# A second copy of x in three buffers instead of two, and both reads of x issued in the first slots of a round

## The chip, the cores and the metric

The kernel runs on one core of a Trainium2 chip. The metric is the device time of one execution in microseconds (us); a profile of one execution is read beside it. TensorE's granted clock has two levels, 1.2 and 2.4 GHz; the profile gives it as a share of the upper one (1.00 or 0.50).

## The reference

The input `x` is 32 sequences of 256 tokens with 128 features. It is normalised, and the normalised `xn` goes into an attention block and into a mixture of experts; both are added to `x`.

```python
xn = _layernorm(x, axis=-1)
x = x + _L0_attn_ref(xn, ...) + _L0_ffn_ref(xn, ...)
...
# attention: layer norm, RMS norm, projections, causal convolution of 4 taps, a gated delta rule
S = S * jnp.exp(g_t)[..., None, None]
kv = jnp.einsum('bhk,bhkv->bhv', k_t, S)
delta = (v_t - kv) * b_t[..., None]
S = S + k_t[..., :, None] * delta[..., None, :]
o = jnp.einsum('bhk,bhkv->bhv', q_t, S)
...
x = x + enc
x_out = jax.nn.gelu(h2 @ W2 + b2, approximate=False) + x
...
# experts: 2 shared and 16 routed, the best 4 of these weighted by softmax
act = jax.nn.gelu(up_r, approximate=False) * gate[:, :, None]
routed = jnp.einsum('tre,rhe->th', act, routed_down)
```

So the raw `x` is needed twice: once to be normalised, and once more, much later, for the outermost sum.

## The kernel before

The 32 sequences are cut into 8 groups of 4 sequences, 1024 tokens each. A round `r` (0 to 8) works on two groups at once: group `g = r` is prepared (projections, convolutions, router, the inverse of a triangular matrix for each chunk of 32 tokens), and group `p = r - 1` goes through the delta rule, in 8 chunks `c`, and through 18 steps of the experts' matmuls (`up`, `GELU`, product with the gates, `down`). Round `r` also finishes group `r - 2` (second norm, W2, output). Each engine has its own program, and the order in it is written out by hand; engines meet through semaphores only.

Buffers of `x`. `xin` is one buffer of 512 KB. It is filled for group `g + 1` by `load_next` (through `load`, L422), read by VectorE at chunk 3 of the round (`statistics`, L976) and by ScalarE at chunk 5 (`normalise`). `xres_` holds `x` once more: it is filled by `load_again` (L460), the experts' result is added to it in the next round at chunks 1 and 5 (`add_ffn`, L1156), then in the round after that GpSimd adds the attention (`sums`, L577) and VectorE the output of W2 (`output`, L1209), and `store` (L448) writes it out at slot 11. There are two such buffers, so `load_again(g)` waits for the store of group `g - 2`.

SyncE (SP) issues all DMAs on one queue, in 18 slots `i` a round. `load_behind(r, i)` ends most slots: it waits until VectorE has done the product of that step (L1148), then issues two DMAs of 128 KB that bring the gates for the step four places on (L478). The other DMAs of a round stand ahead of the slot's gates: the router's gates to DRAM (slot 4, L466), the matrix A to DRAM and back in another layout (slot 8, `relayout`, L428 and L432), the store (slot 11), the inverse to DRAM and back (slot 13, `relayout_back`, L437 and L441, four DMAs of 128 KB made of short pieces), and `load_again` at slot 15. `load_next` stands ahead of slot 0.

The end of a round on TensorE (PE) is a stage of its own: when the inverse is back and turned by VectorE (`turn_inverse`, L987), `merge` and `merge_last` run 8 batches of small 32x32 and 16x16 matmuls (64 records of L1326 each), and between them stand the last steps of the experts (L1307, L1455), the RMS norm's sums, the output gates (L1307) and the projection of the attention (L1514). VectorE then takes the last result (`take_inverse`, L993, L996), and the next round's delta rule starts behind it. This stage is called the merging stage below.

Of the kernel before, what the change touches and what calls it, by code (L numbers as in the profile page):

```python
# [24 lines left out]
ALU = mybir.AluOpType  # L25
# [3 lines left out]
P = 128  # L29
T = 256  # L30
SEQ = 4
N = SEQ * T
TILES = N // P
# [97 lines left out]
def build(nc, x, consts, sel_in, wproj_in, wup_in, wdown_in, wo_in, w2_in, router_in, vecs_in, rowb_in,  # L131
          out, scr_a, scr_t):
    groups = x.shape[0] // N
    ctx = ExitStack()
    with ctx:
        def sb(name, shape, dt=F32):
            return ctx.enter_context(nc.sbuf_tensor(name, shape, dt))
# [14 lines left out]
        def tiles(ap):  # L152
            return ap.rearrange("p (t d) -> p t d", d=P)
# [62 lines left out]
        gateT = sb("gateT", [P, P])  # L216
        gates = sb("gates", [P, DEPTH, HALF])
        hid = sb("hid", [P, DEPTH, HALF])
        xres_ = [sb(f"xres{k}", [P, TILES, P]) for k in range(2)]
        ogate = sb("ogate", [P, 2, N])  # L220
        kg = sb("kg", [P, NCH, C])
        qg = sb("qg", [P, NCH, C])
# [25 lines left out]
        h2, x2, gelT, h2T = tiles(lane_m), tiles(lane_t), lane_m, lane_t  # L248
# [45 lines left out]
        y_stored = Signal("y_stored", 16, 1)  # L294
# [5 lines left out]
        xx2_ready = Signal("residual_sum_ready", 1)  # L300
# [62 lines left out]
        def full_of(g, name, *rest):  # L363

            b, n = bank_at[(name, g, *rest)]
            return full[b].sem, n + 1
# [4 lines left out]
        def copied(g, name, *rest):  # L371

            b, n = bank_at[(name, g, *rest)]
            return free[b].sem, n + 2
# [40 lines left out]
        def _(sp):  # L415
# [5 lines left out]
            def load(g):  # L421
                sp.dma_start(xin[:], x[g * N:(g + 1) * N, :].rearrange("(t p) d -> p t d", p=P)) \  # L422
                    .then_inc(x_loaded.sem, 16)
# [20 lines left out]
            def store(p):  # L444
                if p >= 1:
                    sp.wait_ge(y_stored.sem, y_stored.at(p - 1, 16))
                sp.wait_ge(*copied(p, "final", 1))
                sp.dma_start(out[p * N:(p + 1) * N, :].rearrange("(t p) d -> p t d", p=P), xres_[p % 2][:]) \  # L448
                    .then_inc(y_stored.sem, 16)

            def load_next(g):

                sp.wait_ge(*full_of(g, "rms", 1))
                load(g + 1)

            def load_again(g):

                if g >= 2:
                    sp.wait_ge(y_stored.sem, y_stored.at(g - 2, 16))
                sp.dma_start(xres_[g % 2][:], x[g * N:(g + 1) * N, :].rearrange("(t p) d -> p t d", p=P)) \  # L460
                    .then_inc(xres_loaded.sem, 16)

            def store_gate(g):

                sp.wait_ge(*copied(g, "gateT"))
                sp.dma_start(gate_scr[g % 2].rearrange("e t n -> (e t) n"), gateT[:]).then_inc(gate_stored.sem, 16)  # L466
# [23 lines left out]
            def round_(r):  # L490

                p, g = r - 1, r
                if g + 1 < groups:
                    load_next(g)
                for i in range(NSTEPS):
                    if i == 4 and g < groups:
                        store_gate(g)
                        if g == 0:
                            for at_ in range(DEPTH):
                                load_gate(0, at_)  # L500
                    if i == 8 and g < groups:
                        relayout(g)
                    if i == 11 and p >= 1:
                        store(p - 1)
                    if i == 15 and g < groups:
                        load_again(g)
                    if i == 13 and g < groups:
                        relayout_back(g)
                    load_behind(r, i)
# [10 lines left out]
        def _(pool):  # L520
# [49 lines left out]
            def sums(p):  # L570

                if p + 2 < groups:
                    pool.wait_ge(hn_ready.sem, hn_ready.at(p + 2, 1))
                pool.wait_ge(y_evac.sem, y_evac.at(p, 2))
                pool.wait_ge(*copied(p, "enc", 1))
                pool.wait_ge(*copied(p, "enc", 0))
                pool.tensor_tensor(xres_[p % 2][:], x2, xres_[p % 2][:], ALU.add).then_inc(xx2_ready.sem, 1)  # L577

            def norm_scales(g):
                n = [0]  # L580
# [330 lines left out]
        def _(dve):  # L911
# [238 lines left out]
            def add_ffn(p, hf):  # L1150

                four = slice(4 * hf, 4 * hf + 4)
                dve.wait_ge(xres_loaded.sem, xres_loaded.at(p, 16))
                dve.wait_ge(down_done.sem, down_done.at(p, (hf + 1) * BLKS))
                xres = xres_[p % 2]
                dve.tensor_tensor(xres[:, four, :], tiles(ps[:, BANK_Y, :]), xres[:, four, :], ALU.add) \  # L1156
                    .then_inc(y_evac.sem, 1)

# [43 lines left out]
            def output(p):  # L1202

                dve.wait_ge(xx2_ready.sem, xx2_ready.at(p, 1))
                for hf in range(2):
                    four = slice(4 * hf, 4 * hf + 4)
                    dve.wait_ge(*full_of(p, "final", hf))
                    xres = xres_[p % 2]
                    dve.tensor_tensor(xres[:, four, :], tiles(bank(p, "final", hf)), xres[:, four, :], ALU.add) \  # L1209
                        .then_inc(emptied(p, "final", hf), 1)  # L1210

# [471 lines left out]
```

## Time and profile before

| | us |
|---|---|
| median of 3 runs | 1041.12 |
| lowest and highest | 1036.31, 1049.81 |
| the profiled execution, its own time | 1043.82 |
| its span, first to last instruction | 1042.0 |
| mean granted TensorE clock in it | 0.932 |

The span leaves 1.8 us outside it. The profiled execution is 2.7 us (0.26%) above the median. Times of stages below come from this one execution. PE is the matmul part of TensorE, PEld its weight loads, which have records of their own. A row of a stretch begins with its start and end, then its length, then the busy time of PE, PEld, DVE, ACT and POOL with the number of their records (x...), then the granted clock, the busy share of the DMA engines and what they moved in GB/s. "issue" names time in which an engine waited for nothing that the profile shows. The queue q1 holds every DMA that SP issues; q8 brings instructions from memory.

### The profile page before, as it was taken

To read this page: it belongs to the slowest core of one execution; us is meant where nothing else is said; L and a number is where in the kernel's file an instruction comes from. 1 tells how busy PE (TensorE), PEld (TensorE's weight loads), DVE (VectorE), ACT (ScalarE), POOL (GpSimd) and SP (SyncE) were. 2 spreads that over 40 slices of the span, in tenths; PEclk is the share of its full clock that TensorE was granted. 3 is DMA by queue.
4 is the path that set the end of the run, shared out by engine and by line. 5 is a ranking of instruction groups with operands and counts; after the bars stand their busy time and mean duration, and the time that the engine had idled before them with its cause. 6 is when DMAs were issued, how large, how long until landed. Compare 5 with 4: busy or idle time off the path is not lost.

```text
span 1042.0 us, 43085 instructions
## 1 busy us (share of the span) xinstructions
PE 895.4 (86%) x19112; PEld 645.6 (62%) x19456; DVE 742.3 (71%) x1827; ACT 602.6 (58%) x1071; POOL 301.3 (29%) x380
## 2 busy tenths in 40 slices
PE   1677799889999899989998899989989899889864
PEld 1444576666666676666665676667666676667663
DVE  1376567887879787878779577877869586794351
ACT  3655467465846587466946487456946578233422
POOL 1030004331243213342334113341243223241241
PEclk9688889998999999999999999989999899986996
DMA  3015211350125211440145111441125110440100
GB/s 103 20 61 116 73 33 36 94 134 13 33 79 126 69 33 36 124 124 13 33 105 135 33 33 38 124 102 31 33 76 133 44 33 32 107 124 9 37 24 20
DMA packets 116936, 68.37 MB, mean 66 GB/s; under 512 B 71952, under 2 KB 97808, under 8 KB 116752
## 3 DMA queue, kind: packets, MB, share of 16 engines
q1 hardware_dynamic: 116752, 65.62, 23.6%
q8 instruction: 151, 2.47, 1.0%
q14 instruction: 33, 0.27, 0.1%
HBM read 52.49 MB, written 13.11 MB: 63 GB/s over the span
## 4 chain that ended last, share of the span: by engine, by line
PE 54%; DVE 20%; ACT 12%; issue 8%; DMA 4%; POOL 1%; SPq 1%; POOLq 0%; DVEq 0%; ACTq 0%
PE ps L1307 19%; PE ps L1326 19%; PE ps L1455 8%; DVE conv L935 3%; DVE raw L1218 3%; DVE raw L1219 3%; PE ps L1313 3%; PE ps L1514 2%; ACT raw L827 2%; DMA rl<-scratch_a_dram 2%; PE ps L1359 2%; DVE hid L1148 2%; PE ps L1354 1%; ACT conv L648 1%; DMA scratch_a_dram<-raw 1%
## 5 line engine op out<-in xcount | busy, mean ns | idle before, releaser
L1455 PEld LDWEIGHTS ps<-wdown,hid 128*128 128x128 f32 x1152 | 156.3, 204 | 50.1 <-issue 34.7
L1455 PE MATMUL ps<-wdown,hid 128*128 128x128 f32 x1152 | 167.6, 293 | 7.9 <-DVE hid L1148 7.4
L1307 PE MATMUL ps<-xnT,wup 128*128 128x512 f32 x288 | 160.3, 640 | 10.4 <-ACT raw L837 5.8
L552 POOL TENSOR_TENSOR og<-og,ogate 128x128 f32<-128x128 f32 x128 | 91.5, 735 | 143.9 <-DVE og L1179 143.9
L935 DVE SCALAR_TENSOR_TENSOR conv<-raw,vecs,conv 128x1024 f32<-128x1024 f32 x96 | 124.1, 1293 | 9.3 <-ACT conv L648 7.0
L813 ACT ACTIVATE delta<-ps 128x256 f32<-128x256 f32 x64 | 24.3, 379 | 180.1 <-PE ps L1326 180.1
L522 POOL TENSOR_TENSOR omr<-oms,small 128x4 f32<-128x4 f32 x64 | 24.2, 378 | 356.2 <-DVE oms L1172 356.2
L1307 PE MATMUL ps<-hn,wproj 128*128 128x512 f32 x192 | 105.8, 670 | 7.2 <-DVE hn L1067 3.5
L1148 DVE TENSOR_TENSOR hid<-hid,gates 128x512 f32<-128x512 f32 x128 | 91.2, 719 | 11.8 <-ACT hid L800 11.4
L800 ACT ACTIVATE hid<-ps 128x512 f32<-128x512 f32 x144 | 81.0, 597 | 32.0 <-PE ps L1307 31.6
L1319 PEld LDWEIGHTS <-ident_b 128*128 128x128 bf16 x344 | 35.2, 102 | 103.6 <-DVE resid L1161 34.5
L523 POOL TENSOR_TENSOR orr<-omr,small 128x4 f32<-128x4 f32 x64 | 74.1, 1157 | 5.0
L993 DVE TENSOR_TENSOR rl<-rl,ps 128x512 f32<-128x512 f32 x8 | 5.5, 688 | 78.6 <-PE ps L1326 78.6
L1307 PEld LDWEIGHTS ps<-xnT,wup 128*128 128x128 f32 x288 | 45.0, 194 | 24.8 <-ACT raw L837 6.9
L577 POOL TENSOR_TENSOR xres<-raw,xres 128x1024 f32<-128x1024 f32 x8 | 18.8, 2345 | 138.6 <-DVE hn L1067 111.3
L1326 PE MATMUL ps<-delta,kend 32*32 32x64 f32 x2048 | 44.6, 223 | 13.9 <-ACT delta L813 11.0
L1307 PEld LDWEIGHTS ps<-hn,wproj 128*128 128x128 f32 x192 | 35.0, 205 | 34.5 <-issue 25.2
L817 ACT ACTIVATE o<-ps 128x256 f32<-128x256 f32 x64 | 25.2, 393 | 51.9 <-PE ps L1326 51.9
L645 ACT ACTIVATE raw<-ps 128x512 f32<-128x512 f32 x64 | 39.0, 609 | 25.1 <-DVE conv L935 19.5
L1326 PE MATMUL ps<-resid,ttb 32*32 32x64 f32 x2048 | 41.5, 217 | 12.9 <-DVE resid L1161 12.5
L1326 PE MATMUL ps<-state,kg 32*32 32x64 f32 x2048 | 41.9, 218 | 7.4 <-DVE state L1282 7.2
L1167 DVE TENSOR_TENSOR state<-sdec,ps 128x256 f32<-128x256 f32 x64 | 25.4, 396 | 28.7 <-PE ps L1326 28.7
(152 smaller groups left out, 1917.2 us busy)
## 6 DMA issues: line engine op xcount, KB each, us to landing
gates<-scratch_gate_dram SPq DMA_DIRECT2D x256, 128.0 KB, 3.0
xin<-in_x_dram SPq DMA_DIRECT2D x8, 512.0 KB, 4.4
scratch_a_dram<-raw SPq DMA_DIRECT2D x8, 512.0 KB, 3.3
rl<-scratch_a_dram SPq DMA_DIRECT2D x32, 128.0 KB, 3.6
scratch_t_dram<-raw SPq DMA_DIRECT2D x8, 512.0 KB, 3.1
rl<-scratch_t_dram SPq DMA_DIRECT2D x32, 128.0 KB, 3.7
xres<-in_x_dram SPq DMA_DIRECT2D x8, 512.0 KB, 5.3
out_dram<-xres SPq DMA_DIRECT2D x8, 512.0 KB, 3.9
```

What stands on the lines that cost most here:

```text
L523: return pool.tensor_tensor(dst, tmp, k_(K_MHALF).broadcast_to(list(src.shape)), ALU.pow)
L552: ins = pool.tensor_tensor(bchunk(og, v2, c), bchunk(og, v2, c), bchunk(ogate, v2, c), ALU.mult)
L645: act.activation(raw[b4][:, 2 * hf:2 * hf + 2, PAD:PAD + T], bank(g, "qkv", b4, hf).rearrange("p (s t) -> p s t", t=T), ACT.Copy)
L800: act.activation(hid[:, hid_at(p, n), :], bank(p, "up", n), ACT.Gelu).then_inc(emptied(p, "up", n), 1)
L935: ins = dve.scalar_tensor_tensor(out=cv, in0=raw[b4][:, :, i:i + T], scalar=w, in1=cv, op0=ALU.mult, op1=ALU.add)
L1148: dve.tensor_tensor(h, h, gates[:, at_ % DEPTH, :], ALU.mult).then_inc(hid_ready.sem, 1)
L1218: link(dve.tensor_tensor(m, row, col, ALU.mult))
L1219: return dve.tensor_tensor(diag_t[:, :, 0:j + 1, j + 1:HB], diag_t[:, :, 0:j + 1, j + 1:HB], m, ALU.subtract)
L1307: pe.matmul(bank(g, *job), lhs, rhs, start=True, stop=True).then_inc(filled(g, *job), 1)
L1319: pe.ldweights(ident_b[:], tile_position=(0, 0))
L1326: ins = pe.matmul(ps[r, out_bank, lo:lo + width], lhs(r), rhs(r), start=start, stop=stop, skip_group_check=True)
L1455: ins = pe.matmul(ps[:, BANK_Y, t * P:(t + 1) * P], h[:, t * P:(t + 1) * P], wdown[:, m, :], start=(m == 0 and t == 0), stop=(m == BLKS - ...
```

## The change

`xres_` gets a third buffer, and `load_again(g)` waits for the store of group `g - 3`, which was issued a round earlier. `load_again` moves from slot 15 to slot 3 of the same round, and `load_next` from ahead of slot 0 to slot 1. No other engine's program changes but for the buffer's number.

```diff
--- before.py
+++ after.py
@@ -216,7 +216,7 @@
         gateT = sb("gateT", [P, P])
         gates = sb("gates", [P, DEPTH, HALF])
         hid = sb("hid", [P, DEPTH, HALF])
-        xres_ = [sb(f"xres{k}", [P, TILES, P]) for k in range(2)]
+        xres_ = [sb(f"xres{k}", [P, TILES, P]) for k in range(3)]
         ogate = sb("ogate", [P, 2, N])
         kg = sb("kg", [P, NCH, C])
         qg = sb("qg", [P, NCH, C])
@@ -445,7 +445,7 @@
                 if p >= 1:
                     sp.wait_ge(y_stored.sem, y_stored.at(p - 1, 16))
                 sp.wait_ge(*copied(p, "final", 1))
-                sp.dma_start(out[p * N:(p + 1) * N, :].rearrange("(t p) d -> p t d", p=P), xres_[p % 2][:]) \
+                sp.dma_start(out[p * N:(p + 1) * N, :].rearrange("(t p) d -> p t d", p=P), xres_[p % 3][:]) \
                     .then_inc(y_stored.sem, 16)
 
             def load_next(g):
@@ -455,9 +455,9 @@
 
             def load_again(g):
 
-                if g >= 2:
-                    sp.wait_ge(y_stored.sem, y_stored.at(g - 2, 16))
-                sp.dma_start(xres_[g % 2][:], x[g * N:(g + 1) * N, :].rearrange("(t p) d -> p t d", p=P)) \
+                if g >= 3:
+                    sp.wait_ge(y_stored.sem, y_stored.at(g - 3, 16))
+                sp.dma_start(xres_[g % 3][:], x[g * N:(g + 1) * N, :].rearrange("(t p) d -> p t d", p=P)) \
                     .then_inc(xres_loaded.sem, 16)
 
             def store_gate(g):
@@ -490,9 +490,11 @@
             def round_(r):
 
                 p, g = r - 1, r
-                if g + 1 < groups:
-                    load_next(g)
                 for i in range(NSTEPS):
+                    if i == 1 and g + 1 < groups:
+                        load_next(g)
+                    if i == 3 and g < groups:
+                        load_again(g)
                     if i == 4 and g < groups:
                         store_gate(g)
                         if g == 0:
@@ -502,8 +504,6 @@
                         relayout(g)
                     if i == 11 and p >= 1:
                         store(p - 1)
-                    if i == 15 and g < groups:
-                        load_again(g)
                     if i == 13 and g < groups:
                         relayout_back(g)
                     load_behind(r, i)
@@ -574,7 +574,7 @@
                 pool.wait_ge(y_evac.sem, y_evac.at(p, 2))
                 pool.wait_ge(*copied(p, "enc", 1))
                 pool.wait_ge(*copied(p, "enc", 0))
-                pool.tensor_tensor(xres_[p % 2][:], x2, xres_[p % 2][:], ALU.add).then_inc(xx2_ready.sem, 1)
+                pool.tensor_tensor(xres_[p % 3][:], x2, xres_[p % 3][:], ALU.add).then_inc(xx2_ready.sem, 1)
 
             def norm_scales(g):
                 n = [0]
@@ -1152,7 +1152,7 @@
                 four = slice(4 * hf, 4 * hf + 4)
                 dve.wait_ge(xres_loaded.sem, xres_loaded.at(p, 16))
                 dve.wait_ge(down_done.sem, down_done.at(p, (hf + 1) * BLKS))
-                xres = xres_[p % 2]
+                xres = xres_[p % 3]
                 dve.tensor_tensor(xres[:, four, :], tiles(ps[:, BANK_Y, :]), xres[:, four, :], ALU.add) \
                     .then_inc(y_evac.sem, 1)
 
@@ -1205,7 +1205,7 @@
                 for hf in range(2):
                     four = slice(4 * hf, 4 * hf + 4)
                     dve.wait_ge(*full_of(p, "final", hf))
-                    xres = xres_[p % 2]
+                    xres = xres_[p % 3]
                     dve.tensor_tensor(xres[:, four, :], tiles(bank(p, "final", hf)), xres[:, four, :], ALU.add) \
                         .then_inc(emptied(p, "final", hf), 1)
```

SP is the only engine whose order changes. This is its queue from the inverse's way back in one round to the router's gates in the next, before the change; `rl<-scratch_t` is the inverse coming back, `gates` the experts' gates, `xres` and `xin` the two reads of `x`:

```order
L437 DMA scratch_t_dram<-raw 128x1024
L441 DMA rl<-scratch_t_dram 32x32x32 x4
L478 DMA gates<-scratch_gate_dram 64x512 x4
L460 DMA xres<-in_x_dram 128x8x128
L478 DMA gates<-scratch_gate_dram 64x512 x4
L422 DMA xin<-in_x_dram 128x8x128
L478 DMA gates<-scratch_gate_dram 64x512 x8
L466 DMA scratch_gate_dram<-gateT 128x128
```

And after it:

```order
L437 DMA scratch_t_dram<-raw 128x1024
L441 DMA rl<-scratch_t_dram 32x32x32 x4
L478 DMA gates<-scratch_gate_dram 64x512 x10
L422 DMA xin<-in_x_dram 128x8x128
L478 DMA gates<-scratch_gate_dram 64x512 x4
L460 DMA xres<-in_x_dram 128x8x128
L478 DMA gates<-scratch_gate_dram 64x512 x2
L466 DMA scratch_gate_dram<-gateT 128x128
```

The read into `xres` has left the run of gates behind the inverse and stands two slots behind the read into `xin`, which itself stands behind the first gates of the round. In the first round, where no gates are loaded yet, both reads follow the weights; before the change:

```order
L422 DMA xin<-in_x_dram 128x8x128 x2
L466 DMA scratch_gate_dram<-gateT 128x128
L478 DMA gates<-scratch_gate_dram 64x512 x8
L428 DMA scratch_a_dram<-raw 128x1024
L432 DMA rl<-scratch_a_dram 32x32x32 x4
L478 DMA gates<-scratch_gate_dram 64x512 x8
L437 DMA scratch_t_dram<-raw 128x1024
L441 DMA rl<-scratch_t_dram 32x32x32 x4
L478 DMA gates<-scratch_gate_dram 64x512 x4
L460 DMA xres<-in_x_dram 128x8x128
L478 DMA gates<-scratch_gate_dram 64x512 x4
L422 DMA xin<-in_x_dram 128x8x128
```

And after it:

```order
L422 DMA xin<-in_x_dram 128x8x128 x2
L460 DMA xres<-in_x_dram 128x8x128
L466 DMA scratch_gate_dram<-gateT 128x128
L478 DMA gates<-scratch_gate_dram 64x512 x8
L428 DMA scratch_a_dram<-raw 128x1024
L432 DMA rl<-scratch_a_dram 32x32x32 x4
L478 DMA gates<-scratch_gate_dram 64x512 x8
L437 DMA scratch_t_dram<-raw 128x1024
L441 DMA rl<-scratch_t_dram 32x32x32 x4
L478 DMA gates<-scratch_gate_dram 64x512 x10
L422 DMA xin<-in_x_dram 128x8x128
```

Here the read into `xres` comes right behind the first two reads into `xin`, and the next `xin` has gone behind ten gate loads.

## Rows read from the trace of the kernel before

**Rows 1.** Waits, all engines: us in total, times, longest us
```profile
DVE rl L993 <- PE ps L1326: 78.6, 8, 12.4
```

**Rows 2.** Chain of waits, whole span: start us, us, what
```profile
116.94 2.14 issue
...
233.49 1.89 issue
...
571.70 3.11 issue
...
689.50 2.33 issue
```

**Rows 3.** Stretches: us, PE, PEld, DVE, ACT, POOL, PEclk, DMA share, GB/s
```profile
221.20:239.00 17.80, 15.76 (x561) 11.85 (x570) 9.97 (x11) 11.37 (x15) 3.82 (x4) 1.00 0.30 88
338.70:356.10 17.40, 15.74 (x561) 11.85 (x569) 9.73 (x11) 11.38 (x15) 4.90 (x4) 1.00 0.36 102
453.40:470.50 17.10, 15.74 (x561) 11.89 (x570) 9.80 (x11) 11.40 (x15) 4.96 (x4) 1.00 0.34 96
569.40:589.70 20.30, 17.04 (x561) 13.12 (x569) 9.75 (x11) 11.38 (x15) 4.91 (x4) 0.92 0.28 77
687.20:709.40 22.20, 19.88 (x561) 14.67 (x569) 9.70 (x11) 11.46 (x15) 4.86 (x4) 0.77 0.26 70
808.30:829.30 21.00, 18.43 (x561) 13.73 (x569) 9.70 (x11) 11.48 (x15) 4.88 (x4) 0.84 0.18 50
```

**Rows 4.** Timeline of PE, end of round 5: start us, us, what
```profile
691.83 0.40 PE L1326 MATMUL ps<-rl,brow 32*32 32x16 f32 x11 [2.33 <-issue]
692.15 2.08 PE L1455 MATMUL ps<-wdown,hid 128*128 128x128 f32 x8
```

**Rows 5.** Timeline of PE, end of round 3
```profile
455.82 1.16 PE L1455 MATMUL ps<-wdown,hid 128*128 128x128 f32 x8
```

**Rows 6.** Timeline of SP's DMA issues
```profile
229.27 0.40 SPq L422 DMA_DIRECT2D xin<-in_x_dram  x1
...
604.15 22.26 SPq L478 DMA_DIRECT2D gates<-scratch_gate_dram  x8
...
679.16 2.37 SPq L441 DMA_DIRECT2D rl<-scratch_t_dram  x4
681.86 3.04 SPq L478 DMA_DIRECT2D gates<-scratch_gate_dram  x4
684.95 0.59 SPq L460 DMA_DIRECT2D xres<-in_x_dram  x1
685.86 1.08 SPq L478 DMA_DIRECT2D gates<-scratch_gate_dram  x2
```

**Rows 7.** Page, part 3: queue, packets, MB, share of 16 engines
```profile
q8 instruction: 151, 2.47, 1.0%
```

**Rows 8.** DMA queues, only rows of 677.2 to 689.5
```profile
q1 hardware_dynamic: 5770, 2.27, 80.8%
```

**Rows 9.** DMA queues, 689.5 to 690.7: the instruction queue
```profile
q8 instruction: 1, 0.02, 4.8%
```

**Rows 10.** Page, part 6: KB each, us to landing
```profile
gates<-scratch_gate_dram SPq DMA_DIRECT2D x256, 128.0 KB, 3.0
xres<-in_x_dram SPq DMA_DIRECT2D x8, 512.0 KB, 5.3
```

**Rows 11.** Stretches that end at packets of the instruction queue
```profile
676.00:689.50 13.50, 11.97 (x256) 8.21 (x259) 13.26 (x22) 9.13 (x18) 8.65 (x8) 1.00 0.76 175
609.90:618.00 8.10, 7.24 (x99) 5.34 (x101) 6.40 (x10) 8.02 (x14) 0.90 (x1) 1.00 0.22 67
849.80:859.70 9.90, 8.44 (x162) 6.45 (x167) 8.10 (x14) 9.78 (x17) 1.16 (x1) 1.00 0.17 55
859.70:865.10 5.40, 5.40 (x135) 3.97 (x126) 3.60 (x7) 4.46 (x7) 1.22 (x2) 1.00 0.01 3
```

**Rows 12.** Timeline of DVE, round 5: first reader of xin
```profile
631.40 1.64 DVE L976 BATCH_NORM_STATS2 st<-xin 128x6 f32<-128x128 f32 x8
```

## The prediction

> **What bounds the kernel now.** I began with the waits [rows 1]. At the end of each of the 8 rounds VectorE stands idle in front of L993 until TensorE has finished the merging stage, 78.6 us in all, about 10 us a round. TensorE is the busiest engine of the stage [rows 3], and nothing else is late in it. So a microsecond that TensorE loses there is a microsecond of the round. The list of waits has no row in which VectorE waits for `xres` or for gates to land, and for `xin` only at the start of the program. The two reads of `x` are therefore on nobody's path by themselves.
>
> Next I read the chain of waits for pieces called "issue", in which an engine waits for nothing that the profile shows. There are seven of over 1.2 us; four stand in [rows 2]. They lie in the merging stages. Then I took the merging stage apart, round by round, from the first small matmul to the end of L993 [rows 3]: rounds 1 to 6 in that order, with the same 561 matmul records each. PE is busy 15.74 us in rounds 2 and 3 at clock 1.00, and the stages last 17.8, 17.4 and 17.1 us in rounds 1 to 3, but 20.3, 22.2 and 21.0 us in rounds 4 to 6. There PE's busy time is longer too, and the mean clock is 0.92, 0.77 and 0.84. Something stops TensorE in these stages, and some stops are followed by a stretch at the lower clock.
>
> Round 5 shows what. PE stops in the middle of one batch of 64 equal small matmuls: the last 11 come after 2.33 us of idle time [rows 4]. Between equal matmuls of one loop no semaphore stands, so it ran out of instructions. Instructions come on queue q8, 151 packets in 2.47 MB, 16 KB each [rows 7]. From 677.2 to 689.5 us the instruction queue got no packet, while the data queue moved 5770 [rows 8]; its packet came behind 689.5 [rows 9], right at the end of that traffic, and PE went on at 691.83. What was in the way is SP's list [rows 6]: the four reads of the inverse from 679.16, four gates from 681.86, `xres` at 684.95, two gates behind it. `xres` takes 5.3 us to land [rows 10], that is until 690.2. After the stop the clock is at its lower level: the `down` step of 8 matmuls takes 2.08 us [rows 4], where round 3 has 1.16 us [rows 5].
>
> **The change, part by part.**
>
> The third buffer and its wait. The store of group g - 2 was issued four slots ahead of `load_again`, and no wait of SP for it shows. The new wait is for a store of the round before. Both are worth 0. The buffer costs 4 KB a partition and no time.
>
> Out of the merging stage goes `xres`, from slot 15, and `xin`, from ahead of slot 0. I take as the floor of the stage 16.0 us, PE's 15.74 us and a quarter of a microsecond of real waits; the bounds for it are 15.74 and the 17.1 us of round 3 [rows 3]. Over 16.0 stand 1.8, 1.4 and 1.1 us in rounds 1 to 3, together 4.3, and 4.3, 6.2 and 5.0 us in rounds 4 to 6, together 15.5. In the first three the loss lies mostly behind the read of `xin` (the piece at 233.49 us [rows 2], 1.89 us), in the last three behind `xres`, and there it includes the lower clock. Round 0 has a stop of 2.14 us at the same place [rows 2] and a smaller one, some 3 us. The last round has no merging. Round 7 has no `xin` and no instruction stop, so I give it 0. At most 4.3 + 15.5 + 3 = 22.8 us can come back.
>
> How much of it does? Without `xres` the four reads of the inverse and the gates still hold the queue. The four gates of [rows 6] end their issue at 684.9 and take 3.0 us to land [rows 10], so the instruction packet can come at some 687 to 688 instead of 689.6. From packet to restart 2.2 us go by (689.6 to 691.83), so that PE would go on between 689.2 and 690.2; it ran dry at 689.5. The stop of 2.33 us shrinks to between 0 and 0.7 us, or 0.5 a round, and a short stop leaves the clock at 1.00, as in rounds 1 to 3. That takes 1.5 us off the sum: 21.3.
>
> The same 512 KB now go out in slots 1 and 3. VectorE first reads `xin` at 631.40 us in round 5 [rows 12]; the gates of slot 0 are the first two of a run that begins at 604.15 [rows 6], so the read is issued at about 605.5 and has landed, by `xres`' 5.3 us [rows 10], at 611: 20 us to spare. `xres` has a round to spare. SP waits for nothing new in slot 1, since the RMS sums of the round before are done by then; behind these two reads on its queue stand gates that are needed four steps on. What can suffer is again the instruction packet. PE and PEld made 256 + 259 = 515 records between the packet of 676 us and the stop [rows 11], so I take 515 records as the supply from one packet's arrival to the stop. In slots 1 to 3 of round 5 they make 200 in the 8.1 us between packets [rows 11]; 315 are left when the next arrives; even at round 7's rate behind its packet, 261 records in 5.4 us or 48 a microsecond [rows 11], they last 6.6 us, of which 2.2 are the way from packet to work: 4.4 us of margin. Round 7 is the tightest of those I worked out: 329 made, 186 left [rows 11], 3.9 us, so 1.7 us of margin. `xres` in front of a packet adds between 2.3 us (its 5.3 us against the 3.0 us of the gates that stand there anyway) and 5.3 us [rows 10]. That is a stop of 0.6 to 3.6 us in round 7 and of 0 to 0.9 us in a round like the fifth. I take 1.3 us for all of them, near the lower end, since gates stand there in both kernels.
>
> The sum is 22.8 - 1.5 - 1.3 = 20.0 us. Against the profiled execution's own 1043.8 it gives 1023.8 us; this execution is 2.7 us above the median, and its stops may be a little worse than usual. Measured from the median, 1041.1, the same sum gives 1021.1. I take **1023 us**, 1.7% below the median.
>
> The rows say that a packet of instructions is held until most of `xres` has moved. The Trainium skill, DMA: Bandwidth & Descriptors, section on queues, rings and completion order, says that a DMA engine takes turns between its queues packet by packet; by that the instruction packet waits for one small packet of `xres`, not for 512 KB, and moving `xres` would give nothing. The Trainium skill, Runtime: NRT & Kernel Launch, section on instruction fetch mechanics, says that instructions come in blocks of 16 KB, 256 of them, fetched ahead by the sequencer, and that the crossing of a block is mostly hidden. The block's size agrees with the trace: 16 KB a packet [rows 7], and 515 records from a packet to the stop [rows 11], two blocks' worth. The hiding fails at the stops of [rows 2].
>
> **The rivals.**
>
> 1. The gates, not `xres`, hold the packet. For it: gates stand before and behind `xres` in [rows 6], and without `xres` the two of 685.86 move up. Against it: the packet came within 0.2 us of the end of the heavy traffic, which is `xres`. Then rounds 4 to 6 keep their 15.5 us, and the 4.3 and 3 us behind `xin` come back, less 1.3: 6 us, 1035 us.
> 2. The instruction queue gets its turn at each packet, and the stops come from something in the instruction stream itself. Then the place of the reads is nothing, and the time stays at 1041. For it: the stops are few against 151 packets. Against it: the stop at 689.50 comes 4.5 us behind `xres`, and that at 233.49 comes 4.2 us behind the `xin` of 229.27 [rows 2, 6], two different reads at two places of the stream. (The turn by packets in the Trainium skill, DMA: Bandwidth & Descriptors, leads to this rival.)
> 3. The other side: the stops move along. The mechanism is the same hunger, in slots 1 to 5. It decides at an added delay of over 1.7 us in round 7 and over 4.4 us in round 5. If `xres` and `xin` each hold the packet 5.3 us, there are stops of some 2.5 us in each of 7 rounds, followed by the lower clock for as much again, and again half of that behind `xin`: 7 x 5 = 35 us for `xres` and some 10 us for `xin`, against 21 us won: 24 us worse, 1065 us. A milder form, with one of these reads doing it in half of the rounds, gives 1035 to 1045. Against it: TensorE makes 25 to 48 records a microsecond there [rows 11], and 561 + 570 in 17.1 us, 66 a microsecond, in the merging stage [rows 3].
> 4. The reads don't come in the early slots, because a wait ahead of them is late. In the program's order the only wait ahead is that of slot 0 or 2's product, so I give this nothing.
>
> **How the numbers follow.** The forecast, stops mostly gone, has 0.53. The rival with the gates has 0.19, the one without any effect 0.12, the mild form of the third 0.11, its full form 0.05. The range takes the sum's bounds: all 22.8 us and the floor at 15.74 for six rounds (1.6 us more) from the median give 1016.7, and the 4.8 us from the median to the lowest run beyond that give 1012; upward it takes in the gates' rival and no effect, 1042. About 2% is what a measurement of this kernel can tell from no change, 20.8 us. The sum of 20.0 lies just under it: faster by over 2% 0.37, within 2% 0.59, slower by over 2% 0.04.
>
> **What the profile of the changed kernel would show.** The merging stages of rounds 1 to 6 last 16 to 17 us each with 561 matmuls and a clock of 1.00; if rounds 4 to 6 still last 20 to 22 us, the gates hold the packet. The pieces "issue" of over 1.2 us in the chain are gone from the merging stages; if they stand at chunks 1 to 3 instead, the stops have moved. VectorE waits for no `xin` at L976 after the first. The wait at L993 falls by some 2 us a round. The forecast would be wrong if the lower clock comes in the merging stage without a stop ahead of it.

## The result, and the profile after

The changed kernel takes 1031.11 us (median of 17 runs, 1022.19 to 1042.76) against 1044.49 us of the kernel before (17 runs, 1030.98 to 1053.46). The ratio is 0.9905 with a 95% interval of 0.9875 to 0.9934: 9.9 us, a real gain, and a little under half of the 20.0 us of my sum. The ratio leaves disturbed runs of both kernels out, so it shows less than the two medians do (13.4 us). The profiled execution took 1028.91 us with a span of 1027.1 us, 14.9 us less than before.

First the waits of the changed kernel (us in total, times, longest), answering [rows 1]:

```profile
DVE rl L993 <- PE ps L1326: 65.7, 8, 12.8
```

VectorE waits 65.7 us at L993 instead of 78.6. In the chain of waits, the pieces "issue" of over 1.2 us (start, us), answering [rows 2]:

```profile
180.38 1.37 issue
...
296.31 1.36 issue
...
680.53 1.85 issue
...
798.03 1.51 issue
...
911.74 3.09 issue
```

The pieces of rounds 0 and 1 behind `xin` and the one of round 4 are gone from the merging stages. Those of rounds 5 and 6 are still there, 1.85 and 1.51 us instead of 2.33 and 2.58. Two new ones stand in the middle of rounds 1 and 2, some 60 us behind the merging stage before them; my third rival had stops in slots 1 to 5, much earlier in a round. (The last one, at 911.74, stands just ahead of round 7's stage and is a wait for the inverse to be turned; it is in both kernels.) Next the merging stages of rounds 1 to 6, in the columns of [rows 3]:

```profile
218.80:234.90 16.10, 15.79 (x561) 11.95 (x570) 9.94 (x12) 11.31 (x15) 3.75 (x4) 1.00 0.14 45
333.30:350.10 16.80, 15.79 (x561) 11.85 (x569) 9.70 (x11) 11.38 (x15) 4.88 (x4) 1.00 0.12 39
449.60:465.50 15.90, 15.61 (x561) 11.88 (x570) 9.82 (x11) 10.85 (x14) 2.34 (x3) 1.00 0.10 32
563.30:579.00 15.70, 15.43 (x561) 11.71 (x569) 9.75 (x12) 11.39 (x15) 4.89 (x4) 1.00 0.13 37
678.20:697.20 19.00, 17.02 (x561) 13.09 (x569) 9.72 (x11) 11.37 (x15) 4.89 (x4) 0.91 0.09 31
795.60:817.00 21.40, 19.87 (x561) 14.69 (x570) 9.76 (x12) 11.53 (x15) 4.92 (x4) 0.76 0.08 28
```

The four stages of rounds 1 to 4 last 15.7 to 16.8 us at clock 1.00, as forecast. Those of rounds 5 and 6 last 19.0 and 21.4 us, with a mean clock of 0.91 and 0.76. The sum of the six fell from 115.8 to 104.9 us; the forecast was 97.5. The 7.4 us between lie in rounds 5 and 6 (40.4 against 33 us). PE's timeline in round 5 of the changed kernel, answering [rows 4]:

```profile
682.38 0.30 PE L1326 MATMUL ps<-rl,brow 32*32 32x16 f32 x11 [1.85 <-issue]
682.60 1.69 PE L1455 MATMUL ps<-wdown,hid 128*128 128x128 f32 x8
```

It is the same place, to the record: the last 11 of 64 small matmuls come late. The clock drops again too, though less far: 1.69 us for the `down` step, between the 1.16 and 2.08 us of [rows 4, 5]. What did SP issue there? Its timeline, answering [rows 6]:

```profile
670.48 2.37 SPq L441 DMA_DIRECT2D rl<-scratch_t_dram  x4
672.90 39.81 SPq L478 DMA_DIRECT2D gates<-scratch_gate_dram  x10
712.75 0.59 SPq L422 DMA_DIRECT2D xin<-in_x_dram  x1
720.74 2.36 SPq L478 DMA_DIRECT2D gates<-scratch_gate_dram  x4
723.15 0.59 SPq L460 DMA_DIRECT2D xres<-in_x_dram  x1
```

`xres` is gone and the gates follow each other. `xin` goes out at 712.75, behind the first gates of the next round, and `xres` at 723.15, as planned. The rows of the data queue from 671.8 to 679.9 us (packets, MB, share), where the instruction queue has none:

```profile
q1 hardware_dynamic: 4176, 1.25, 77.0%
```

And from 679.9 to 681.1 us:

```profile
q8 instruction: 1, 0.02, 4.8%
```

So the packet came at about 679.95, when the loads had ended, and TensorE had started the stage at 678.1. It came 1.9 us behind the start of the stage; in the kernel before it was 2.6 us (689.6 against 687.05). With half a megabyte out of the way it came 0.7 us earlier, where I had counted on 1.6 to 2.6. That is the miss, and the experiments ask why.

### The profile page after: what moved, and what is told of

Read it like the earlier page. It is cut to its first block, busy times and chain, and to the rows that moved or that the text cites. A ratio compares the mean times of both kernels' runs of the same rounds, so it can differ in the third digit from the quotient of the medians.

```text
span 1027.1 us, 43085 instructions
## 1 busy us (share of the span) xinstructions
PE 888.4 (86%) x19112; PEld 637.9 (62%) x19456; DVE 742.8 (72%) x1827; ACT 603.2 (59%) x1071; POOL 298.6 (29%) x380
## 4 chain that ended last, share of the span: by engine, by line
PE 54%; DVE 21%; ACT 12%; issue 7%; DMA 4%; POOL 1%; SPq 1%; POOLq 0%; DVEq 0%; ACTq 0%
PE ps L1307 19%; PE ps L1326 19%; PE ps L1455 8%; DVE conv L935 4%; DVE raw L1218 3%; DVE raw L1219 3%; PE ps L1313 3%; PE ps L1514 2%; ACT raw L827 2%; DMA rl<-scratch_a_dram 2%; ACT conv L648 2%; PE ps L1359 2%; DVE vtok L1135 1%; DVE hid L1148 1%; DMA scratch_a_dram<-raw 1%
## 5 line engine op out<-in xcount | busy, mean ns | idle before, releaser
L552 POOL TENSOR_TENSOR og<-og,ogate 128x128 f32<-128x128 f32 x128 | 88.9, 715 | 147.5 <-DVE og L1179 147.5
L1307 PE MATMUL ps<-hn,wproj 128*128 128x512 f32 x192 | 104.9, 665 | 6.1 <-DVE hn L1067 3.2
L993 DVE TENSOR_TENSOR rl<-rl,ps 128x512 f32<-128x512 f32 x8 | 5.5, 688 | 65.7 <-PE ps L1326 65.7
```

The source lines that it names most:

```text
L552: ins = pool.tensor_tensor(bchunk(og, v2, c), bchunk(og, v2, c), bchunk(ogate, v2, c), ALU.mult)
L1307: pe.matmul(bank(g, *job), lhs, rhs, start=True, stop=True).then_inc(filled(g, *job), 1)
```

## Experiments

Merging stages are measured as above, from the first small matmul to the end of L993. "The packet" is the one of which TensorE runs short first in that stage.

### Only xres moved

```diff
+                if g + 1 < groups:
+                    load_next(g)
                 for i in range(NSTEPS):
-                    if i == 1 and g + 1 < groups:
-                        load_next(g)
                     if i == 3 and g < groups:
```

The diff is against the changed kernel. 

> Third buffer and xres in slot 3, but xin stays ahead of slot 0. Theory one (an instruction packet is held as long as the data queue moves anything heavy: x, gates or the inverse alike): the stops behind xin in rounds 0 to 3 come back (2.1, 1.9, 0.9, 0.5 us before), those of rounds 4 to 6 are as in the changed kernel; 4 to 6 us slower than the changed kernel, ratio to the kernel before about 0.995. Rival (only xres matters, xin is harmless): the same as the changed kernel, 0.990. Rival (the stops come from the instruction stream, not from the data queue): stops at any place, 1.00.

Measured: 0.9991 (0.9938 to 1.0045). PE's timeline, rounds 1 and 4, the rows behind a stop:

```profile
237.80 0.23 PE L1326 MATMUL ps<-raw 16*32 16x16 f32 x3 [1.68 <-issue]
...
582.29 0.36 PE L1326 MATMUL ps<-rl,brow 32*32 32x16 f32 x18 [1.54 <-issue]
```

And SP's, round 1:

```profile
231.90 0.40 SPq L422 DMA_DIRECT2D xin<-in_x_dram  x1
```

The stop behind `xin` in round 1 starts at 236.1, 4.2 us behind its issue; round 2 has one too. Rounds 3 to 6 stop at the first matmuls, by 1.5 to 1.8 us: round 4 by 1.54 instead of 3.11, but round 3 is new among them. So moving `xres` alone is worth nothing that can be measured, where my sum gave it 14 us (15.5 less 1.5). Of the three cases the first is nearest, but more came back than it said.

### Only xin moved

```diff
-                if g + 1 < groups:
-                    load_next(g)
                 for i in range(NSTEPS):
+                    if i == 1 and g + 1 < groups:
+                        load_next(g)
```

Against the kernel before. 

> Only xin is moved, to slot 1; two buffers, xres stays in slot 15. Theory one: rounds 4 to 6 keep stops of 2.3 to 3.1 us with the lower clock behind them (merging stages of 20 to 22 us), rounds 0 to 3 lose the stops behind xin; ratio 0.994 to 0.997. Rival (only xres matters): 1.00.

Measured: 0.9929 (0.9861 to 0.9997), 7.4 us, and by the interval anything from 0.3 to 14.5. Stretches of rounds 1 and 3 to 6:

```profile
222.40:242.00 19.60, 18.03 (x558) 14.03 (x567) 9.80 (x12) 10.56 (x14) 2.21 (x2) 0.84 0.18 52
...
455.40:471.90 16.50, 15.65 (x561) 11.91 (x570) 9.82 (x11) 11.43 (x15) 4.99 (x4) 1.00 0.26 76
570.10:591.10 21.00, 17.66 (x561) 13.79 (x570) 9.94 (x12) 11.34 (x15) 3.78 (x4) 0.84 0.18 49
688.80:711.30 22.50, 19.52 (x561) 14.73 (x570) 9.79 (x11) 11.57 (x15) 4.96 (x4) 0.77 0.17 46
810.40:829.90 19.50, 17.01 (x561) 13.10 (x570) 9.75 (x11) 11.38 (x15) 4.93 (x4) 0.91 0.18 54
```

Round 3 is short, 4 to 6 stay at 19.5 to 22.5 us. The size of the gain is that of the `xin` term of my sum, 4.3 and 3 us, but this profile doesn't show it where the term had it. Rounds 2 and 3 became shorter by 0.5 and 0.6 us; round 1 lasts 19.6 us instead of 17.8, at the lower clock for a part of it, behind a stop at the old place:

```profile
236.18 0.29 PE L1326 MATMUL ps<-raw 16*32 16x16 f32 x3 [1.22 <-issue]
```

The last read of x had gone out 15 us earlier, at 219.9; in between SP issued only gates. I had expected this stop to go, and it shows that a stop at this place does not need `xin`.

### Gates behind the merging stage

The gates that SP loads in slots 13 to 16 are for the first products of the next round. Here they wait until the stage is nearly done:

```diff
-                    load_behind(r, i)
+                    if i < 13 or g >= groups:
+                        load_behind(r, i)
+                if g < groups:
+                    sp.wait_ge(*full_of(g, "mergeZ"))
+                    for i in range(13, NSTEPS):
+                        load_behind(r, i)
```

Against the changed kernel. 

> The changed kernel, and the eight gate loads of slots 13 to 16 wait until the merging stage is done (they are for the next round's first products). Theory one: with no gates behind the inverse's way back, the instruction packet comes at latest some 5 us behind the last read of the inverse, before TensorE runs dry; no stop of over 0.5 us in the merging stages of rounds 1 to 6, each 17 to 17.5 us from the inverse's turn to its end, and 8 to 10 us less than the changed kernel's profile (ratio 0.980 to 0.985 to the kernel before). Rival (the read of the inverse alone holds the packet, or the stream itself stops): rounds 5 and 6 still stop by 1.5 to 1.9 us, 0.990. Other side: the gates come late for the first product of the next round, VectorE waits for a DMA at L1148, 1.00 or more.

Measured: 0.988 (0.9822 to 0.9937), median 1030.0; the changed kernel's 0.9905 lies inside this interval, and 0.980 to 0.985 was forecast. The stages of rounds 5 and 6:

```profile
677.20:694.70 17.50, 15.86 (x561) 12.01 (x570) 9.80 (x11) 11.45 (x15) 4.97 (x4) 1.00 0.02 5
793.10:810.30 17.20, 15.87 (x561) 12.00 (x570) 9.80 (x11) 11.47 (x15) 4.98 (x4) 1.00 0.02 5
```

They are at clock 1.00 and 17.5 and 17.2 us long, but the stop is still there (PE, round 5):

```profile
680.85 0.30 PE L1331 MATMUL ps<-rl,brow 32*32 32x16 f32 x11 [1.24 <-issue]
```

Now look at what the DMA engines did ahead of it; the last two columns are their share and GB/s:

```profile
673.00:674.00 1.00, 1.00 (x11) 1.00 (x10) 1.00 (x3) 0.97 (x4) 1.00 (x2) 1.00 0.89 126
...
675.00:676.00 1.00, 0.64 (x5) 0.65 (x6) 1.00 (x4) 1.00 (x3) 0.58 (x1) 1.00 0.00 0
...
677.00:678.00 1.00, 0.73 (x65) 0.80 (x66) 1.00 (x2) 1.00 (x4) 1.00 (x2) 1.00 0.00 0
```

From 674.1 us on they moved nothing. The packet came in the window 678.2 to 679.3:

```profile
q8 instruction: 1, 0.02, 7.6%
```

This breaks my theory. For four microseconds nothing stood in the packet's way, and it did not come. It came 1.1 us after the stage had begun at 677.2, and in round 6 1.2 us. The plainest reading is that it had not been asked for before; a request itself has no record in the trace. Round 3 of this kernel has a late packet too, with a stop of 1.27 us behind it. The DMA engines had been all but idle for 3.8 us (first row), and the packet came 1.4 us behind the stage's start at 445.5, in the window 446.5 to 447.5 (second row):

```profile
443.00:446.80 3.80, 2.67 (x71) 1.71 (x73) 3.77 (x7) 3.80 (x8) 2.96 (x3) 1.00 0.01 2
...
q8 instruction: 1, 0.02, 6.0%
```

### The same with the reads in their old slots

The same edit on the kernel before. 

> The kernel before with the same delay of the gate loads; xres stays in slot 15, right behind the inverse, and xin ahead of slot 0. Theory one: xres alone still holds the packet in rounds 4 to 6, but from 3 us earlier, so stops of 0 to 1.5 us there; those behind xin grow, since xin now stands behind eight gate loads, outside of the merging stage, so they go too. Ratio 0.985 to 0.995. Rival (gates alone were the hold-up, x is harmless): as gates_late. Rival (stops come from the stream): 1.00.

Measured: 0.9917 (0.9859 to 0.9976). Rounds 4 and 5:

```profile
562.80:583.80 21.00, 19.42 (x561) 14.66 (x569) 9.73 (x11) 11.26 (x15) 3.60 (x3) 0.76 0.02 4
683.10:702.90 19.80, 18.62 (x561) 13.64 (x570) 9.80 (x12) 11.57 (x15) 4.96 (x4) 0.83 0.02 4
```

Without gates, with `xres` still behind the inverse, the stages stop by 1.6 and 1.1 us and the lower clock follows. In rounds 5 and 6 the packet came 1.0 and 1.2 us behind the stage's start, as it did without `xres`. In round 4 it came 1.5 us behind, where it had been 4.2 us ahead. So `xres` can cost a round its packet, but in rounds 5 and 6 something else did.

### Where the packet is asked for

Next I counted TensorE's records. Two whole rounds of the kernel before, from one stage's start to the next:

```profile
453.35:569.30 115.95, 106.83 (x2389) 77.08 (x2432) 93.16 (x227) 75.14 (x135) 38.15 (x48) 0.99 0.27 72
569.30:687.05 117.75, 107.95 (x2389) 78.26 (x2432) 93.04 (x227) 75.18 (x135) 38.13 (x48) 0.97 0.27 70
```

PE and PEld have 2389 + 2432 = 4821 records, and the trace holds 29 more of TensorE's sequencer that no view counts: 4850, which is 19 blocks of 256 less 14. (The queue q8 brought 151 packets for TensorE's 38804 records, one for 257, which fits 256 of its instructions in each.) So the stage's start moves back by 14 places in a block each round. Counted from the first instruction it lies at place 9, 251, 237, 223, 209, 195 and 147 in rounds 1 to 7, in every kernel above. In rounds 1 and 2 the packet was there 4 to 5.5 us ahead of the stage in all of them. In rounds 5 and 6 it never was. In rounds 3 and 4 it was now ahead, now behind. That fits a request which stands at a fixed place of the block, some 215 by my guess: in rounds 5 and 6 it would lie behind the instruction that waits for the inverse, and couldn't be made until the stage begins.

Two things do not fit it. In round 3 of the kernel with late gates the stage starts at place 237 and place 215 was passed 3.3 us earlier, with next to nothing moving from 443 on, and the packet was late all the same. And away from the stages packets come at lower places: in the same kernel one began at 666.05, while TensorE waited with the instruction at place 188, 0.7 us before that wait ended. So the place is not shown. What can be tested is whether the place of the stage in the stream decides. Idle weight loads in round 0, where TensorE waits anyway, shift everything behind them:

```diff
                     up(r, 2 * c)
+                    if r == 0 and c == 5:
+                        for _ in range(26):
+                            hold()
```

Against the changed kernel. 

> The changed kernel with 26 idle weight loads on TensorE in round 0, at chunk 5, where it waits for the inverse; they do nothing but shift every later instruction by 26 places in its stream. Counted in blocks of 256 records, the merging stage of rounds 1 to 7 starts at place 9, 251, 237, 223, 209, 195, 147 of a block in every profile so far; with the shift at 35, 21, 7, 249, 235, 221, 173. Theory A (each instruction packet is asked for at a fixed place of the block, near 215 to 220; in rounds 5 and 6 this lies behind TensorE's wait for the inverse, so the packet can't be asked for before the merging stage begins, and then comes too late whatever the queue does): the stops of 1.9 and 1.5 us in rounds 5 and 6 vanish or become a race in round 6, their merging stages fall from 20.5 and 22.8 us to 17.5; 5 to 8 us less than the changed kernel, 0.980 to 0.985 of the kernel before. Theory B (gates and inverse hold the packet, wherever it is asked for): stops stay, 0.990.

Measured: 0.9822 (0.9753 to 0.9891), median 1024.5; the interval just meets that of the changed kernel (0.9875 to 0.9934). Rounds 5 and 6:

```profile
684.80:700.50 15.70, 15.44 (x561) 11.72 (x569) 9.78 (x12) 11.39 (x15) 4.91 (x4) 1.00 0.11 37
799.60:820.00 20.40, 18.50 (x561) 13.62 (x570) 9.80 (x11) 11.57 (x15) 4.96 (x4) 0.83 0.11 30
```

Round 5, now at place 235, fell from 19.0 to 15.7 us: the packet came 2.4 us ahead of the stage. Round 6, at 221, did not gain: its packet came 1.9 us behind. The profiled execution took 1031.8 us, 2.9 more than that of the changed kernel: round 3 has a stop of 1.62 us late in its stage instead, and lasts 19.4 us where it had 15.9. So the profile shows that the stop of round 5 went with the place; that the shift is worth 0.8% rests on the times alone. The opposite shift, 228 places forward, which is 28 back in a block of 256:

```diff
+                    if r == 0 and c in (4, 5):
+                        for _ in range(114):
+                            hold()
```

> The same with 228 idle weight loads in round 0, chunks 4 and 5: the merging stages start at place 237, 223, 209, 195, 181, 167, 119. Theory A: rounds 3 and 4, free of stops in the changed kernel's profile, now stop by 1.5 to 2 us at the first matmuls of the merging stage, rounds 5 and 6 by about as much or less; with the shift's own cost in round 0 some 5 to 15 us slower than the changed kernel, 1.00 to 1.01 of the kernel before. Theory B: no change in the pattern, rounds 5 and 6 stop and 3 and 4 don't; 0.99 to 1.00.

Measured: 0.994 (0.9896 to 0.9983), between the changed kernel and the one before, and better than the 1.00 to 1.01 that I expected; its interval meets that of the changed kernel. Rounds 3 and 4, which had no stop in it:

```profile
450.40:470.50 20.10, 18.52 (x561) 13.76 (x570) 9.81 (x11) 11.54 (x15) 4.97 (x4) 0.83 0.10 30
569.90:589.80 19.90, 18.61 (x561) 13.65 (x570) 9.87 (x11) 11.37 (x15) 3.71 (x4) 0.83 0.08 29
```

And the row behind the stop in round 3, the same 11 matmuls as in round 5 before:

```profile
454.32 0.30 PE L1326 MATMUL ps<-rl,brow 32*32 32x16 f32 x11 [1.50 <-issue]
```

The two rounds stand at places 209 and 195 now, and behave as rounds 5 and 6 did: their packets come 1.7 and 1.4 us behind the start. Rounds 5 and 6, at 181 and 167, stop later in the stage, by 1.0 and 1.4 us. No DMA was changed in either kernel.

### The same shift with the old reads

The 26 idle weight loads in the kernel before. 

> The kernel before, with the same 26 idle weight loads. Theory A with the queue's part: the packets of rounds 5 and 6 are now asked for ahead of the merging stage, while the inverse, gates and xres move; as in round 4 of the kernel before (place 223, asked for early, packet 2.9 us behind the stage's start, stop of 3.1 us) they are held until xres is in, so stops of 2 to 3 us remain in at least one of rounds 5 and 6; ratio 0.99 to 1.00. If the place alone decides (the queue is harmless): no stops at the first matmuls of rounds 5 and 6, ratio 0.985.

Measured: 1.0027 (0.9983 to 1.0071). Rounds 5 and 6:

```profile
690.10:712.20 22.10, 17.92 (x561) 13.94 (x570) 9.78 (x12) 11.43 (x15) 4.94 (x4) 0.85 0.25 71
809.90:832.30 22.40, 19.58 (x561) 14.69 (x569) 9.72 (x11) 11.48 (x15) 4.88 (x4) 0.77 0.16 46
```

Round 5 stands at place 235 as it did with the new reads, where its packet had come 2.4 us ahead; here it came 4.0 us behind the start of the stage. With `xres` in slot 15 the right place is not enough. So two conditions stand side by side: the place of the stage in the stream, and no large read in the queue. Round 3 with late gates met both and was late, so they are not the whole either.

### The drift taken out

```diff
                     up(r, 2 * c)
+                    if r >= 2 and g is not None and c in (5, 6):
+                        for _ in range(7 if after is not None else 20):
+                            hold()
```

On the kernel with late gates. 

> The changed kernel with the eight gate loads of slots 13 to 16 behind the merging stage, and in each of rounds 2 to 6 14 idle weight loads on TensorE (40 in round 7) at chunks 5 and 6, which cancel the drift: the merging stages start at place 9 of a block in rounds 1 to 6, and near 1 in round 7. Theory A: no stop of over 0.5 us at the first matmuls of any merging stage and none at the lower clock in rounds 1 to 6; each 17 to 17.5 us; 1010 to 1018 us, 0.970 to 0.978 of the kernel before, the best so far. Theory B: as the kernel with late gates, 0.988, or 7 us slower through the idle weight loads (70 + 40 at 0.1 us, where they are not hidden).

Measured: **0.9748** (0.9681 to 0.9816), median 1020.1 us, the fastest of all (5 runs); the ratio is in the range that I expected, the median 2 us above it. Rounds 1 to 6 (this profiled execution took 1027.4 us, 7.3 above the median):

```profile
219.60:235.60 16.00, 15.65 (x562) 11.89 (x570) 9.85 (x12) 11.45 (x15) 4.98 (x4) 1.00 0.02 5
333.80:350.30 16.50, 15.81 (x561) 11.92 (x570) 9.79 (x12) 11.42 (x15) 4.94 (x4) 1.00 0.02 5
448.10:464.00 15.90, 15.61 (x561) 11.87 (x570) 9.82 (x11) 11.44 (x15) 4.99 (x4) 1.00 0.02 4
562.40:578.50 16.10, 15.57 (x561) 11.80 (x570) 9.78 (x11) 11.43 (x15) 4.96 (x4) 1.00 0.02 4
678.40:694.30 15.90, 15.74 (x561) 11.88 (x570) 9.76 (x11) 11.41 (x15) 4.92 (x4) 1.00 0.02 4
794.30:811.00 16.70, 15.63 (x561) 11.83 (x570) 9.78 (x12) 11.41 (x15) 4.92 (x4) 1.00 0.02 4
```

Six stages of 15.9 to 16.7 us at clock 1.00, 97.1 us in all: the 97.5 that I had forecast for the change alone. The stages are 7.8 us shorter than in the changed kernel's profile, the whole execution only 1.5: behind the last merging stage this one took 94.3 us and that one 89.7. With the gates left in their slots, on the changed kernel: 

> The changed kernel with the idle weight loads of the steady kernel alone (14 in each of rounds 2 to 6, 40 in round 7), the gate loads back in slots 13 to 16. Theory A: with the merging stages at place 9 in rounds 1 to 6 the packet is asked for and served 4 to 5 us ahead of the stage, before the gates move; no stops at the first matmuls, stages of 17 to 18 us; 0.975 to 0.982. If the gates' delay was what made the steady kernel fast: 0.988.

Measured: 0.9848 (0.9802 to 0.9894), above the 0.975 to 0.982 that I expected. Rounds 4 and 5:

```profile
570.80:586.80 16.00, 15.64 (x562) 11.83 (x571) 9.71 (x12) 11.04 (x15) 3.52 (x3) 1.00 0.10 33
686.30:705.70 19.40, 18.74 (x561) 14.15 (x570) 9.77 (x11) 11.43 (x15) 4.94 (x4) 0.82 0.10 32
```

No stage stops at its first matmuls any more. Yet round 2 stops later, by 1.49 us, and in round 5 the clock falls with no stop over 0.39 us ahead of it in the stage: 19.4 us at 0.82. (This profiled execution took 1036.2 us, 11.3 above the median.) The gates' delay makes the difference to the kernel above, 1% by the ratios, whose intervals still touch. Last, the drift taken out with both reads of x in their old slots: 

> The kernel before, both reads of x in their old slots, with the same idle weight loads. Theory A: as in its rounds 1 and 2 (place 9 and 251) the packet is served 4 to 5 us ahead of the stage, so rounds 4 to 6 lose their stops of 2.3 to 3.1 us at the first matmuls although xres stays in slot 15; later packets still stand behind xres and xin, some 0.5 to 2 us a round. Stages of 17.5 to 19 us instead of 20.3 to 22.2; ratio 0.985 to 0.992. If the reads' place is what matters: 1.00.

Measured: 1.0065 (1.0037 to 1.0093), slower than before and outside my range. PE's stops in round 4:

```profile
581.03 0.66 PE L1326 MATMUL ps<-rl,brow 32*32 32x16 f32 x56 [0.46 <-issue]
589.65 0.28 PE L1326 MATMUL ps<-raw 16*32 16x16 f32 x3 [1.65 <-issue]
```

The stop at the first matmuls is gone; of 3.11 us there is nothing over 0.46 left. In its place there is one of 1.65 us at 588.0, 4.4 us behind the issue of `xin` at 583.6, and rounds 1 to 5 all have one of 1.4 to 2.2 us there. In the kernel before, only rounds 0 to 2 had one of over 0.9 us there. Holding the place fixed had put a packet behind `xin` in every round, and added the idle weight loads.

## Why the prediction was wrong

1. **What bounds the kernel** held: TensorE in the merging stages, stopped for want of instructions. The two shifts of the stream move the stops without touching a DMA.
2. **The xin term** (4.3 + 3 us) came out at 7.4 us when `xin` was moved alone, with an interval of 0.3 to 14.5. The agreement is partly luck: that profile gained 0.5 and 0.6 us in rounds 2 and 3 and lost 1.8 in round 1, which kept a stop of 1.22 us with no read of x near it.
3. **The xres term failed.** It was the step "the instruction packet can come at some 687 to 688 instead of 689.6", with a stop of 0 to 0.7 us and the clock left at 1.00: 1.5 us left over in rounds 4 to 6 of 15.5. The profile has 7.4 us more than the forecast in rounds 5 and 6, with stops of 1.85 and 1.51 us and the lower clock behind them. On that scale the packet came at 688.9, 1.9 us behind the stage's start. I had read the packet's lateness as a wait in a queue, and took the end of the traffic for its release. In rounds 5 and 6 it came behind the stage's start by 1.1 and 1.2 us with an empty queue, by 1.9 and 1.7 us with gates, by 2.6 and 2.4 us with gates and `xres`. So `xres` cost those rounds 0.7 us each, and not the whole stop. Of the rest, 1.1 us are there with nothing in the way and went when the stage stood elsewhere in the stream; a late request explains it, and why the request is late, and where it stands, stays open. In round 4 the term had its full size in this profile, 20.3 to 15.7 us, but with `xres` alone moved the whole kernel gained nothing. The evidence was in my own rows: the same read at the same slot, and no stop at the first matmuls in rounds 1 to 3. I had explained only the rounds that stopped.
4. **A short stop leaves the clock at 1.00.** The forecast used this for stops of up to 0.7 us; those that came were longer. As a rule it doesn't hold: stops of 1.24 us in the late-gates kernel were followed by clock 1.00, those of 1.85 and 1.51 us here, and one of 1.23 us in round 4 of the kernel with 228 idle loads, by the lower level. Rounds 1 to 3, where even 1.89 us left the clock at 1.00, were too few to read it from.
5. **The new slots**, 1.3 us, about held: from the end of one stage to the turn of the next inverse, rounds 1 to 7 took 679.2 us in all before and 679.7 us after.
6. The profile's 14.9 us are in the main 10.9 in the stages of rounds 1 to 6, 2.5 in that of round 0, where I had put 3, and 1.7 behind the last merging stage, which my sum had at nothing. The rest, from these 14.9 us to the 9.9 us of the ratio: rounds 3 and 4 are a race. In this profile they won it (packets 4.1 and 1.5 us ahead); in two other kernels, with late gates and with `xres` alone moved, round 3 lost it, and its stage took 1.8 and 5.1 us longer. Races differ from run to run, which also fits the spread of some 2% in all these kernels. That they make up just this difference was not shown.

Of the rivals, the first (the gates hold the packet) had a part in it: with the drift gone their delay is worth a further 1% by the ratios. The second (the instruction stream itself) got a chance of 0.12, because each stop followed a read of x. It was a good part of the answer. By the Trainium skill's rule of turns by packet (DMA: Bandwidth & Descriptors, section on queues, rings and completion order) an instruction packet would wait for a packet of a large read ahead of it, not for all of the read. If the packet was asked for early, the trace doesn't bear that out: at place 235 the packet came 2.4 us ahead of the stage without `xres` in the queue and 4.0 us behind its start with it. The Trainium skill's section on instruction fetch mechanics (Runtime: NRT & Kernel Launch), with blocks of 256 instructions that are fetched one after the other, is what led to the count of places. The trace agrees as far as two shifts of the stream moved the stops of rounds 3, 4 and 5 as counted.

## What to carry to other kernels

When TensorE stops in the middle of a run of equal instructions, count its records from the start in blocks of 256 and see at which place of a block the dense stretch begins, in the rounds that stop and in those that don't; the good places have to be found by trial. Here 26 idle instructions far ahead of a wait took 3.3 us off round 5's stage; moving `xres` as well as `xin` had taken 4.6 us off round 4's. Then keep large transfers out of the few microseconds ahead of and within the dense stretch, all of them: moving one of two leaves the other to stop the next packet. And before pricing a cause, ask why it did nothing in the rounds where it was equally present.

## What the runs showed of the hardware

- An instruction packet can be late with idle DMA engines: nothing was moved for 4.1 us, and the packet came 1.1 us behind the end of a semaphore wait (round 5 with late gates).
- The same stage can stop or not by its place in the instruction stream alone: round 5's packet came 1.9 us behind its start at place 209 and 2.4 us ahead at place 235; round 3's 4.1 us ahead at place 237 and 1.7 us behind at place 209.
- The clock can fall to its lower level inside a merging stage without a stop: round 5 with the drift out and the gates in place, 0.62 in the mean from 700 to 706 us.
- TensorE resumed 1.3 to 1.5 us after the packet had ended (in round 5 before: packet at 689.61, 0.92 us long, work at 691.83; in round 5 after: 679.95, 0.92 and 682.38).
- With `xres` in the queue, the packet came 2.9 us (round 4 before, place 223) and 4.0 us (round 5 with 26 idle loads, place 235) behind the start of the stage; without it, at the same two places, 1.5 and 2.4 us ahead.
